# Cross-attention and a 4-bit FFN with LoRA on 8 cores: places shared in place, a deeper fetch, and GpSimd taken out of the FFN loop

## The chip, the cores and the metric

The kernel runs on the 8 cores of one Trainium2 chip. Each core computes two of the 16 batches on its own; nothing is exchanged between cores. The time is the device time of the slowest core in microseconds (us). The engines are called TensorE (PE), VectorE (DVE), ScalarE (ACT), GpSimd (POOL) and SyncE (SP); SP only issues DMAs here. A profile shows one execution on its slowest core.

## The reference, cut to what matters

```
x  (16,112,512)   ctx (16,375,512)   mask (16,112,375), all fp32
def xattn(h, mask, k_cache, v_cache, ...):      # h = layernorm(x)
    Q = h @ Wq.T + bq;  K_new = h @ Wk.T + bk;  V_new = h @ Wv.T + bv
    K = ctx with its last 112 rows replaced by K_new;  V the same with V_new
    return softmax(Q @ K.T / sqrt(512) + mask) @ V
def ffn(h, ...):                                # h = layernorm(x after attention)
    w_up   = ((w_up_q   - 7.5) * repeat(w_up_scale, 64)).T      # (512, 2048), int 0..15
    w_down = ((w_down_q - 7.5) * repeat(w_down_scale, 64)).T    # (2048, 512)
    hid = relu(h @ w_up + b_up + h @ up_lora_a @ up_lora_b)     # LoRA rank 16
    return hid @ w_down + b_down + hid @ down_lora_a @ down_lora_b
x = x + xattn(layernorm(x), ...);  x = x + ffn(layernorm(x), ...)
```

## The kernel before, in words

Everything is written by hand: each engine has one list of instructions in a fixed order, and semaphores make one engine wait for another. An engine that waits holds up all that stands behind the wait in its own list. This is what sets the order of work around the change.

Precision: a product of fp32 values is made of three passes of fp32r. Each operand is split into a high half (a copy to fp32r, done by ScalarE) and a low half (the value less its high half, a subtraction by VectorE or GpSimd). The passes are high by high, high by low, low by high (`PASSES`). So every weight has the steps "raw, real (dequantised), high, low".

Stages on a core, 224 rows (two batches of 112):
- x is normalised (`ln_*`), transposed (L699) and split. The weights of K, Q and V arrive in `w_stage`, are split, and the products of K (L752), Q and V (L693, in `product`) run. The Q product writes to two PSUM banks (`Q = (6, 7)`), so it waits for `q_low`.
- The raw keys of the context, `kctx_raw`, are split (`kctx_high` on ScalarE, `kctx_low` on GpSimd, L274), scores are computed (L770), the softmax is taken (`softmax_shift`, `exponentials`), and its result transposed (L706). `vctx_high`, `vctx_low` (L279), `v_evacuate`, `v_high`, `v_low` make the halves of V. `attend(b)` (L693 again) is the product with V; it waits for `p_lo`, `v_lo` and `vctx_lo`.
- `attended` (L560), `attended_stats`, GpSimd's `inv_root` (L270) and `y_apply` (L495) give the second normalised input; it is transposed and split into `zT` (`z_high` L397, `z_low` L577).
- The LoRA weights arrive in one load, `lora_raw`, 1440 KB. ScalarE copies the high halves (L389, L393), GpSimd subtracts the low ones (L291, L296), with its two `inv_root` for the second normalisation between them. The LoRA A weights are repeated four times to fill 128 columns. A product of z with LoRA A gives u (L793), which is copied and split as `u_stack` (L468, L616).
- The FFN loop has 16 turns, each for 128 of the 2048 hidden units. In turn n TensorE runs up(n) (L803, 12 matmuls, and L814 for LoRA B), then for the turn before `lora_down_a` (L822, 2) and `down` (L830, 6). ScalarE makes the hidden tile in `hidden(n)`: L424 the raw one, L425 its high half `hid_hi`. VectorE makes its low half, `hid_low` (L609). The last product, L845, adds LoRA B of the down side.

The weights of the loop: `q_raw` holds the 4-bit weights as int32, 512 KB for a turn, in 3 places; `w_real` has 2 places, `up_w` and `down_w` have 4. VectorE dequantises both halves of a turn (`dequantise_up` L589, `dequantise_down` L597) and subtracts for up (`up_low` L602); ScalarE copies the high halves (`up_high` L406, `down_high` L415); GpSimd subtracts for down (`down_low` L284), and does the LoRA lows and the bias of y (L324) between them. The orders in the loop, with AHEAD = 2:

```
VectorE, turn n:  dequantise_up(n+2); hid_low(n); dequantise_down(n+2); up_low(n+2)
ScalarE, turn n:  hidden(n); [n == 0: down_high(1)]; up_high(n+2); down_high(n+2)
GpSimd,  turn n:  down_low(n), and a LoRA low or a bias add in turns 1, 2, 3, 5, 7
```

Of the kernel before, what the change touches and what calls it, by code (L numbers as in the profile page):

```python
# [15 lines left out]
ALU = mybir.AluOpType  # L16
# [7 lines left out]
P = 128  # L24
# [25 lines left out]
WARM = (12, 0, 4, 7, 1, 2)  # L50
RAW_SLOTS, REAL_SLOTS, SPLIT_SLOTS, AHEAD = 3, 2, 4, 2


def build(nc, x, mask, ctx_k, ctx_v, w_qkv, cols, rows, scale_up, scale_down, lora, q_up_down, out):
    with ExitStack() as ctx:
# [35 lines left out]
        v_raw = m.sb("v_raw", [P, NB, VT, E], F32)  # L91
        v_split = [m.sb(f"v_split{h}", [P, NB, VT, E], F32R) for h in range(2)]
# [27 lines left out]
        wq_split = [m.sb(f"wq_split{h}", [P, KT, E], F32R) for h in range(2)]  # L120
        over = Map(split_at)
        up_w = [[over.sb(f"up_w{n}_{h}", [P, KT, P], F32R) for h in range(2)] for n in range(SPLIT_SLOTS)]
        down_w = [[over.sb(f"down_w{n}_{h}", [P, E], F32R) for h in range(2)] for n in range(SPLIT_SLOTS)]
        assert over.at <= m.at


        kctx_at = m.at
        kctx_raw = m.sb("kctx_raw", [P, NB, KT, CPAD], F32)
        over = Map(kctx_at)
        scale_up_sb = over.sb("scale_up_sb", [P, HT, P], F32)  # L130
        assert over.at <= m.at


# [764 lines left out]
```

## Time and profile before

| | us |
|---|---|
| median of 3 runs (lowest to highest) | 120.25 (119.64 to 120.47) |
| span of the profiled execution, slowest core (3) | 117.9 |
| spans of all cores in it | 114.1 to 117.9 |
| busy in it: TensorE / VectorE / ScalarE / GpSimd | 97.1 / 86.0 / 54.6 / 51.0 |

The span goes from a core's first to its last instruction in the one profiled execution; the time of a run also holds what lies around the span, so the two are compared with the difference kept. A busy time says how long an engine had work in hand, not that it set the pace. The chip moved 18.40 MB for this core, 156 GB/s over the span.

### The profile page before, as it was taken

How to read it: one execution, taken by the hardware profiler on the slowest of the kernel's cores; microseconds unless marked ns; L12 is line 12 of the kernel's file. 1: busy time of each engine (PE TensorE's matmuls, PEld its weight loads, DVE VectorE, ACT ScalarE, POOL GpSimd, SP SyncE). 2: the span in 40 equal slices, each digit the busy share in tenths (PEclk: the TensorE clock that was granted, in tenths of full speed). 3: DMA queues.
4: the chain of work that ended last, by engine and by line, in shares of the span. 5: the costliest groups of instructions: out<-in, count | busy, mean ns of one | idle time of the engine just before them, and what ended most of it. 6: DMA issues, size and time to landing. Idle time of an engine off the chain costs nothing.

```text
span 117.9 us, 1570 instructions; the slowest of 8 cores (114.1 to 117.9 us)
## 1 busy us (share of the span) xinstructions
PE 97.1 (82%) x556; PEld 77.8 (66%) x556; DVE 86.0 (73%) x123; ACT 54.6 (46%) x104; POOL 51.0 (43%) x42
## 2 busy tenths in 40 slices
PE   6969909999859792279985999989899999999960
PEld 2239909999547442059964777867578888888820
DVE  0577075465146987987699999999999999997260
ACT  4073189730483395131542644538255566664300
POOL 3030009700392069910199582874555555544000
PEclk9999997699999999555898699999999999999999
DMA  4898999979999882000470343762356655100004
GB/s 83 248 183 158 331 375 280 189 159 315 314 347 330 257 256 106 0 6 0 95 235 26 79 146 131 178 183 31 147 178 178 178 146 167 49 0 0 3 0 156
DMA packets 5991, 18.40 MB, mean 156 GB/s; under 512 B 800, under 2 KB 1024, under 8 KB 5728
## 3 DMA queue, kind: packets, MB, share of 16 engines
q1 hardware_dynamic: 5984, 18.31, 53.7%
q8 instruction: 4, 0.07, 0.2%
q14 instruction: 3, 0.02, 0.1%
HBM read 17.85 MB, written 0.46 MB: 155 GB/s over the span
## 4 chain that ended last, share of the span: by engine, by line
PE 28%; DMA 24%; DVE 19%; POOL 7%; issue 7%; ACT 6%; SPq 5%; DVEq 1%; POOLq 0%; ACTq 0%
DMA lora_raw<-in_lora 14%; PE ps L830 11%; PE ps L803 10%; DMA kctx_raw<-in_ctx_k 10%; DVE w_real L597 5%; DVE w_real L589 4%; POOL kT L274 4%; DVE hidT L609 4%; DVE x_norm L495 3%; DVE up_w L602 3%; PE ps L822 3%; POOL lora_b_up L291 2%; ACT hid_raw L424 2%; PE ps L793 2%; ACT hidT L425 1%
## 5 line engine op out<-in xcount | busy, mean ns | idle before, releaser
L284 POOL TENSOR_TENSOR down_w<-w_real,down_w 128x512 fp32r<-128x512 f32 x16 | 24.6, 1536 | 27.1 <-ACT down_w L415 26.9
L803 PEld LDWEIGHTS ps<-xT,up_w 128*128 128x128 f32 x192 | 24.9, 202 | 4.3 <-DVE up_w L602 3.2
L803 PE MATMUL ps<-xT,up_w 128*128 128x224 f32 x192 | 25.6, 285 | 1.4 <-DVE up_w L602 1.2
L830 PE MATMUL ps<-down_w,hidT 128*112 128x512 f32 x96 | 26.1, 409 | 0.0
L609 DVE TENSOR_TENSOR hidT<-hid_raw,hidT 128x224 fp32r<-128x224 f32 x16 | 15.7, 979 | 5.3 <-ACT hidT L425 5.3
L830 PEld LDWEIGHTS ps<-down_w,hidT 128*112 128x112 f32 x96 | 16.4, 183 | 3.9
L415 ACT ACTIVATE down_w<-w_real 128x512 fp32r<-128x512 f32 x16 | 10.1, 631 | 17.8 <-DVE w_real L597 17.8
L589 DVE SCALAR_TENSOR_TENSOR w_real<-q_raw,scale_up_sb 128x512 f32<-128x512 int32 x16 | 14.2, 885 | 0.6 <-DMA q_raw<-in_q_up_down 0.6
L602 DVE TENSOR_TENSOR up_w<-w_real,up_w 128x512 fp32r<-128x512 f32 x16 | 14.0, 879 | 0.0
L597 DVE SCALAR_TENSOR_TENSOR w_real<-q_raw,scale_down_sb 128x512 f32<-128x512 int32 x16 | 13.1, 816 | 0.0
L406 ACT ACTIVATE up_w<-w_real 128x512 fp32r<-128x512 f32 x16 | 10.1, 629 | 6.3 <-DVE w_real L589 6.3
L726 PE MATMUL ps<-zeros 128*128 128x512 bf16 x26 | 9.4, 511 | 1.1 <-POOL zeros L259 1.1
L693 PE MATMUL ps<-xT,wq_split 128*128 128x224 f32 x48 | 7.2, 323 | 3.2 <-DVE wq_split L512 3.2
L274 POOL TENSOR_TENSOR kT<-kctx_raw,kT 128x1056 fp32r<-128x1056 f32 x2 | 4.9, 2454 | 10.9 <-ACT kT L361 10.9
L822 PE MATMUL ps<-hidT,lora_a_down 128*128 128x224 f32 x32 | 7.7, 323 | 2.2 <-DVE hidT L609 2.2
L693 PEld LDWEIGHTS ps<-xT,wq_split 128*128 128x128 f32 x48 | 7.1, 239 | 3.4 <-DVE wq_split L512 3.4
L424 ACT ACTIVATE hid_raw<-ps,cols_sb 128x224 f32<-128x224 f32 x16 | 6.9, 432 | 3.7 <-PE ps L814 3.7
L279 POOL TENSOR_TENSOR v_split<-v_raw,v_split 128x1024 fp32r<-128x1024 f32 x2 | 4.7, 2380 | 8.7 <-ACT v_split L370 8.7
L699 PE MATMUL ps<-ident,x_norm 112*128 112x112 f32 x16 | 3.1, 336 | 6.3 <-DVE x_norm L495 6.3
L699 PEld LDWEIGHTS ps<-ident,x_norm 112*128 112x128 f32 x16 | 2.1, 174 | 8.2 <-DVE x_norm L495 6.7
L822 PEld LDWEIGHTS ps<-hidT,lora_a_down 128*128 128x128 f32 x32 | 5.0, 196 | 3.7 <-DVE hidT L609 2.9
L425 ACT ACTIVATE hidT<-ps,cols_sb 128x224 fp32r<-128x224 f32 x16 | 7.0, 439 | 0.0
(77 smaller groups left out, 132.1 us busy)
## 6 DMA issues: line engine op xcount, KB each, us to landing
q_raw<-in_q_up_down SPq DMA_DIRECT2D x16, 512.0 KB, 3.8
w_stage<-in_w_qkv SPq DMA_DIRECT2D x4, 512.0 KB, 11.4
lora_raw<-in_lora SPq DMA_DIRECT2D x1, 1440.0 KB, 16.5
kctx_raw<-in_ctx_k SPq DMA_DIRECT2D x2, 528.0 KB, 11.1
w_stage<-in_w_qkv SPq DMA_DIRECT2D x4, 256.0 KB, 5.0
v_raw<-in_ctx_v SPq DMA_DIRECT2D x2, 512.0 KB, 17.1
scale_up_sb<-in_scale_up SPq DMA_DIRECT2D x1, 1024.0 KB, 13.0
rows_sb<-in_rows SPq DMA_DIRECT2D x2, 256.0 KB, 16.7
```

The source lines that it names most:

```text
L274: pool.tensor_tensor(kT[1][:, b, :, S:KPAD], kctx_raw[:, b, :, :], raw(kT[0][:, b, :, S:KPAD]), ALU.subtract).then_inc(kctx_lo, 1)
L284: pool.tensor_tensor(down_w[n % SPLIT_SLOTS][1][:], w_real[:, n % REAL_SLOTS, 1, :], raw(down_w[n % SPLIT_SLOTS][0][:]), ALU.subtract).the ...
L406: act.activation(up_w[n % SPLIT_SLOTS][0][:].rearrange("p k h -> p (k h)"), w_real[:, n % REAL_SLOTS, 0, :], ACT.Copy).then_inc(up_hi, 1)
L415: act.activation(down_w[n % SPLIT_SLOTS][0][:], w_real[:, n % REAL_SLOTS, 1, :], ACT.Copy).then_inc(down_hi, 1)
L589: dve.scalar_tensor_tensor(w_real[:, n % REAL_SLOTS, 0, :].rearrange("p (k h) -> p k h", k=KT), q_raw[:, n % RAW_SLOTS, 0, :].rearrange("p ...
L597: dve.scalar_tensor_tensor(w_real[:, n % REAL_SLOTS, 1, :], q_raw[:, n % RAW_SLOTS, 1, :], -ZERO_POINT, scale_down_sb[:], ALU.add, ALU.mul ...
L602: dve.tensor_tensor(up_w[n % SPLIT_SLOTS][1][:].rearrange("p k h -> p (k h)"), w_real[:, n % REAL_SLOTS, 0, :], raw(up_w[n % SPLIT_SLOTS][ ...
L609: dve.tensor_tensor(hidT[1][:, n % 2, :], hid_raw[:, n % 2, :], raw(hidT[0][:, n % 2, :]), ALU.subtract).then_inc(hid_lo, 1)
L693: last = pe.matmul(dst, lhs(a, s), rhs(b, s), start=(s == 0 and (a, b) == PASSES[0]), stop=(s == steps - 1 and (a, b) == PASSES[-1]))
L803: pe.matmul(ps[:, HID[n % 2], 0:T], up_w[n % SPLIT_SLOTS][a][:, k, :], zT[b][:, k, :], start=(k == 0 and (a, b) == PASSES[0]), stop=False)
L822: mm = pe.matmul(ps[:, LORA_V, 0:T], lora_a_down[:, n, :, :, :].rearrange("p q j r -> p (q j r)"), hidT[b][:, n % 2, :], start=(n == 0 and ...
L830: mm = pe.matmul(ps[0:S, ACC[b], :], hidT[a][:, n % 2, rows_of(b)], down_w[n % SPLIT_SLOTS][c][:], start=(n == 0 and (a, c) == PASSES[0]), ...
```

## The change

It keeps what is computed and changes places, order and engines.

- Raw, dequantised and low halves of a loop weight share one place and are worked on in place (`Map.shared`); the same for the projection weights and V. The loop weights are fetched in pairs of turns, 1 MB for a load, into 7 places; the high halves have 8. All but the last pair are fetched without waiting for the loop. `w_real`, `w_stage`, `up_w` and `down_w` are gone.
- One high and one low step of 128x1024 for a turn instead of two of 128x512 (`weights_high`, `weights_low`), one `dequantise_down` of 128x1024 for a pair. AHEAD is 3.
- GpSimd does nothing after its two `inv_root` of the second normalisation. `down_low`, the LoRA lows and the bias of y go to VectorE.
- The LoRA load is issued after the K product and not after `kctx_low`. LoRA A weights are 32 columns wide; `u_stack` and `vl_stack` are filled by two copies in `stack_high`.
- The Q product has four PSUM banks. The exponentials go ahead of `vctx_high`, both transposes of the softmax ahead of the second V product; up(0) and up(1) run ahead of `lora_up(0)`.
- One more warming matmul (`WARM`), and some loads in another order.

```diff
-RAW_SLOTS, REAL_SLOTS, SPLIT_SLOTS, AHEAD = 3, 2, 4, 2
+PAIR_SLOTS, HIGH_SLOTS, AHEAD = 7, 8, 3
...
+            def shared(self, names, shape, dts):
+                at = self.at
+                tiles = []
+                for name, dt in zip(names, dts):
+                    self.at = at
+                    tiles.append(self.sb(name, shape, dt))
+                return tiles
...
+        pairs = [Map(at).shared((f"q_raw{i}", f"w_real{i}", f"w_lo{i}"), [P, 2, 2, E], (I32, F32, F32R))
+                 for i, at in enumerate(pair_at)]
+        highs = [Map(at).sb(f"w_hi{i}", [P, 2, E], F32R) for i, at in enumerate(high_at)]
...
-        Q, P_T, HID = (6, 7), (6, 7), (6, 7)
+        Q, P_T, HID = (6, 7, 0, 1), (6, 7), (6, 7)
...
SP:
             sp.dma_start(scale_down_sb[:], scale_down).then_inc(s_scale, 16)
-            sp.wait_ge(kctx_hi, NB)
-            sp.wait_ge(kctx_lo, NB)
             sp.dma_start(scale_up_sb[:], scale_up).then_inc(s_scale, 16)
+            def load_q(i):
+                if i in (2, 3):
+                    sp.wait_ge(qproj, KT)
+                elif i == 4:
+                    sp.wait_ge(kctx_hi, NB)
+                    sp.wait_ge(kctx_lo, NB)
+                elif i in (5, 6):
+                    sp.wait_ge(vproj, NB)
+                elif i >= PAIR_SLOTS:
+                    sp.wait_ge(down_done, 2 * (i - PAIR_SLOTS) + 2)
+                slot = i % PAIR_SLOTS
+                sp.dma_start(pairs[slot][0][:].rearrange("p n w e -> p n (w e)"),
+                             q_up_down[2 * i:2 * i + 2].rearrange("n p w e -> p n (w e)")).then_inc(s_q[slot], 16)
             load_q(0)
-            sp.wait_ge(wk_lo, KT)
-            sp.wait_ge(wq_lo, 2)
+            sp.wait_ge(kproj, KT)
             sp.dma_start(lora_raw[:], lora).then_inc(s_lora, 16)
             load_q(1)
GpSimd, after kctx_low and vctx_low:
-            a_low(1, lora_a_up, LORA_A_UP, KT)
-            b_low(2, lora_b_up, 0, LORA_B_UP, quarter)
-            inv_root(NB)
-            b_low(2, lora_b_up, 1, LORA_B_UP, quarter)
-            inv_root(NB + 1)
-            for n in range(HT):
-                down_low(n)
...
+            for b in range(NB):
+                inv_root(NB + b)
ScalarE:
+            def weights_high(n):
+                if n >= HIGH_SLOTS:
+                    act.wait_ge(down_done, n - HIGH_SLOTS + 1)
+                elif n == 2:
+                    act.wait_ge(scored, NB)
                 act.wait_ge(up_real, n + 1)
+                act.wait_ge(down_real, n // 2 + 1)
+                act.activation(flat(w_high(n)[:]), flat(w_real(n)), ACT.Copy).then_inc(w_hi, 1)
+            def stack_high(stack, bank, done):
+                first, third = slice(0, 2 * R), slice(4 * R, 6 * R)
+                act.activation(stack[first, :], ps[first, bank, 0:T], ACT.Copy).then_inc(done, 1)
+                act.wait_ge(done, 1)
+                act.activation(stack[third, :], raw(stack[first, :]), ACT.Copy).then_inc(done, 1)
...
             for b in range(NB):
+                exponentials(b)
+            for b in range(NB):
                 vctx_high(b)
-            for b in range(NB):
-                exponentials(b)
             p_high(0)
             v_high(0)
             p_high(1)
+            weights_high(0)
             v_high(1)
-            up_high(0)
             act.wait_ge(s_lora, 16)
... (LoRA A up, B up in two halves, A down, B down)
+            weights_high(1)
             for b in range(NB):
                 z_high(b)
-            up_high(1)
             act.wait_ge(u_done, 1)
+            stack_high(u_stack, LORA_U, u_hi)
+            weights_high(2)
             for n in range(HT):
                 hidden(n)
-                if n == 0:
-                    down_high(1)
                 if n + AHEAD < HT:
-                    up_high(n + AHEAD)
-                    down_high(n + AHEAD)
+                    weights_high(n + AHEAD)
VectorE:
+            def dequantise_down(i):
+                raw_tile, real, _ = pairs[i % PAIR_SLOTS]
+                dve.wait_ge(s_q[i % PAIR_SLOTS], 16 * (i // PAIR_SLOTS) + 16)
+                dve.scalar_tensor_tensor(real[:, :, 1, :], raw_tile[:, :, 1, :], -ZERO_POINT,
+                                         scale_down_sb[:].unsqueeze(1).broadcast_to([P, 2, E]),
+                                         ALU.add, ALU.mult).then_inc(down_real, 1)
+            def weights_low(n):
+                dve.wait_ge(w_hi, n + 1)
+                dve.tensor_tensor(flat(w_low(n)), flat(w_real(n)), raw(flat(w_high(n)[:])),
+                                  ALU.subtract).then_inc(w_lo, 1)
...
+            p_low(0)
             v_evacuate(0)
-            p_low(0)
+            p_low(1)
+            dequantise_up(0)
             v_low(0)
-            dequantise_up(0)
+            dequantise_down(0)
             v_evacuate(1)
-            p_low(1)
+            weights_low(0)
             v_low(1)
-            dequantise_down(0)
+            dequantise_up(1)
... (attended, attended_stats, y_apply for both batches, as before)
-            dequantise_up(1)
+            a_low(lora_a_up, LORA_A_UP, KT, a_up_hi, a_up_lo)
             for b in range(NB):
                 z_low(b)
-            for n in range(AHEAD):
-                up_low(n)
+            b_low(lora_b_up, LORA_B_UP, 0, H // 4, b_up_hi, 1, b_up_lo)
+            weights_low(1)
             dve.wait_ge(u_hi, 1)
             stack_low(u_stack, LORA_U, u_lo)
+            a_low(lora_a_down, LORA_A_DOWN, HT, a_down_hi, a_down_lo)
+            dequantise_up(2)
             dequantise_down(1)
             for n in range(HT):
-                if n + AHEAD < HT:
-                    dequantise_up(n + AHEAD)
+                ahead = n + AHEAD
                 hid_low(n)
-                if n + AHEAD < HT:
-                    dequantise_down(n + AHEAD)
-                    up_low(n + AHEAD)
+                if ahead - 1 < HT and n > 0:
+                    weights_low(ahead - 1)
+                if ahead < HT:
+                    dequantise_up(ahead)
+                    if ahead % 2 == 0:
+                        dequantise_down(ahead // 2)
+                if n == 0:
+                    weights_low(2)
+                elif n in (1, 4, 6):
+                    b_low(lora_b_up, LORA_B_UP, {1: 1, 4: 2, 6: 3}[n], H // 4, b_up_hi, 1 + (n > 1), b_up_lo)
+                elif n in (8, 9):
+                    add_bias(n - 8)
+                elif n == 10:
+                    b_low(lora_b_down, LORA_B_DOWN, 0, E, b_down_hi, 1, b_down_lo)
TensorE:
             v_product(0)
             p_transpose(0)
+            p_transpose(1)
             v_product(1)
-            p_transpose(1)
...
-            for n in range(HT):
-                up(n)
-                if n > 0:
-                    lora_down_a(n - 1)
-                    down(n - 1)
+            up(0)
+            up(1)
+            lora_up(0)
+            lora_up(1)
+            for n in range(1, HT):
+                if n > 1:
+                    up(n)
+                    lora_up(n)
+                lora_down_a(n - 1)
+                down(n - 1)
```

## Rows read from the trace of the kernel before

**Rows 1.** Span and granted TensorE clock of the slowest core.

```profile
core 3: 117.9 us, clock 0.928
```

**Rows 2.** The page's row of GB/s, one number for each 2.95 us.

```profile
GB/s 83 248 183 158 331 375 280 189 159 315 314 347 330 257 256 106 0 6 0 95 235 26 79 146 131 178 183 31 147 178 178 178 146 167 49 0 0 3 0 156
```

**Rows 3.** Time line, start and duration first: first hidden tile, fourteenth, last product.

```profile
57.52 0.44 ACT L425 ACTIVATE hidT<-ps,cols_sb 128x224 fp32r<-128x224 f32 x1
...
104.94 0.44 ACT L425 ACTIVATE hidT<-ps,cols_sb 128x224 fp32r<-128x224 f32 x1
...
113.18 0.69 PE L845 MATMUL ps<-lora_b_down,vl_stack 128*112 128x512 f32 x2
```

**Rows 4.** Time line of one late turn of the loop; idle time before in brackets.

```profile
88.76 1.54 POOL L284 TENSOR_TENSOR down_w<-w_real,down_w 128x512 fp32r<-128x512 f32 x1 [1.66 <-ACT down_w L415]
...
88.92 0.44 ACT L425 ACTIVATE hidT<-ps,cols_sb 128x224 fp32r<-128x224 f32 x1
...
89.39 1.17 DVE L609 TENSOR_TENSOR hidT<-hid_raw,hidT 128x224 fp32r<-128x224 f32 x1 [0.23 <-ACT hidT L425]
...
90.47 0.68 DVE L597 SCALAR_TENSOR_TENSOR w_real<-q_raw,scale_down_sb 128x512 f32<-128x512 int32 x1
...
91.25 0.63 ACT L415 ACTIVATE down_w<-w_real 128x512 fp32r<-128x512 f32 x1 [1.36 <-DVE w_real L597]
...
91.78 0.43 ACT L424 ACTIVATE hid_raw<-ps,cols_sb 128x224 f32<-128x224 f32 x1
...
92.11 0.44 ACT L425 ACTIVATE hidT<-ps,cols_sb 128x224 fp32r<-128x224 f32 x1
```

**Rows 5.** Chain that ended last, one late turn: start, us, what.

```profile
100.34 0.37 PE ps L822 x2
100.71 1.39 PE ps L830 x6
102.10 1.33 PE ps L803 x12
103.43 0.11 PE ps L814
```

**Rows 6.** Time line of VectorE in the loop, around 72 us.

```profile
71.96 0.38 DVE L609 TENSOR_TENSOR hidT<-hid_raw,hidT 128x224 fp32r<-128x224 f32 x1
...
72.26 0.68 DVE L597 SCALAR_TENSOR_TENSOR w_real<-q_raw,scale_down_sb 128x512 f32<-128x512 int32 x1
...
72.86 0.68 DVE L602 TENSOR_TENSOR up_w<-w_real,up_w 128x512 fp32r<-128x512 f32 x1
```

**Rows 7.** Groups by line and form up to 56 us: count, busy us, mean ns.

```profile
L512 DVE SCALAR_TENSOR_TENSOR wv_split<-w_stage,wv_split 128x1024 fp32r<-128x1024 f32 x2 | 2.4, 1216 | 0.0
...
L351 ACT ACTIVATE wv_split<-w_stage 128x1024 fp32r<-128x1024 f32 x2 | 2.1, 1061 | 0.8 <-DMA w_stage<-in_w_qkv 0.6
```

**Rows 8.** Time line of VectorE: the first dequantisation.

```profile
37.42 0.69 DVE L589 SCALAR_TENSOR_TENSOR w_real<-q_raw,scale_up_sb 128x512 f32<-128x512 int32 x1 [0.64 <-DMA q_raw<-in_q_up_down]
```

**Rows 9.** Time line from attend(1) to the split of u.

```profile
40.20 2.32 PE L693 MATMUL ps<-v_split,pT 128*112 128x512 f32 x9 [0.74 <-issue]
...
42.64 0.75 DVE L560 SCALAR_TENSOR_TENSOR y<-ps,inv_sum,x_in 112x512 f32<-112x512 f32 x1
...
44.37 0.16 DVE L491 TENSOR_SCALAR var_eps<-mean_var 112x1 f32<-112x1 f32 x1
...
46.29 0.61 POOL L270 TENSOR_TENSOR rstd<-var_eps,minus_half 112x1 f32<-112x1 f32 x1
...
46.94 3.78 DVE L495 TENSOR_SCALAR x_norm<-y,mean_var,rstd 112x512 f32<-112x512 f32 x1 [0.45 <-POOL rstd L270]
...
52.40 0.62 DVE L577 TENSOR_TENSOR xT<-ps,xT 128x448 fp32r<-128x448 f32 x1 [0.54 <-ACT xT L397]
...
54.51 0.36 ACT L468 ACTIVATE u_stack<-ps 128x224 fp32r<-128x224 f32 x1 [1.62 <-PE ps L793]
```

**Rows 10.** Time line of TensorE: one down product early in the loop.

```profile
64.39 2.76 PE L830 MATMUL ps<-down_w,hidT 128*112 128x512 f32 x6
```

More of the change, by code:

```diff
@@ L124, in build, with projection @@
-        assert over.at <= m.at
+        scale_up_sb = m.sb("scale_up_sb", [P, HT, P], F32)
+        def projection(name):
+            raw_tile, low = m.shared((f"{name}_raw", f"{name}_lo"), [P, KT, E], (F32, F32R))
+            return raw_tile, [m.sb(f"{name}_hi", [P, KT, E], F32R), low]
+        wk_at = m.at
+        wk_raw, wk_split = projection("wk")
+        lora_raw = Map(wk_at).sb("lora_raw", [P, LORA_COLS], F32)
+        wq_at = m.at
+        wq_raw, wq_split = projection("wq")
+        wv_at = m.at
@@ L139, in build @@
[L139 to L140 removed]
+        pair_bytes, high_bytes = 4 * 4 * E, 4 * 2 * E
+        m.at = max(m.at, kT_at + 6 * high_bytes)
+        own_at = m.at
+        pair_at = [own_at, own_at + pair_bytes, wq_at, wq_at + pair_bytes, kctx_at,
+                   wv_at, wv_at + pair_bytes]
+        m.at += 2 * pair_bytes
+        high_at = [m.at, m.at + high_bytes] + [kT_at + i * high_bytes for i in range(6)]
+        m.at += 2 * high_bytes
@@ L143, in build, with w_low, w_high, w_part @@
+        def w_low(n):
+            return pairs[n // 2 % PAIR_SLOTS][2][:, n % 2, :, :]
+        def w_high(n):
+            return highs[n % HIGH_SLOTS]
+        def w_part(h, n, which):
+            return (w_high(n), w_low(n))[h][:, which, :]
         ps = ctx.enter_context(nc.psum_tensor("ps", [P, 8, 512], F32))
@@ L610, in hid_low, with b_low, a_low @@
                                   ALU.subtract).then_inc(hid_lo, 1)
+            def b_low(tile, at, i, n, high, needed, done):
+                dve.wait_ge(high, needed)
+                part = tile[P // 2:P, i * n:(i + 1) * n]
+                dve.tensor_tensor(part, lora_raw[P // 2:P, at + i * n:at + (i + 1) * n], raw(part),
+                                  ALU.subtract).then_inc(done, 1)
+            def a_low(tile, at, tiles, high, done):
+                dve.wait_ge(high, 1)
+                dve.tensor_tensor(tile[:, :, 1, :], lora_raw[:, at:at + tiles * R].rearrange("p (t r) -> p t r", r=R),
+                                  raw(tile[:, :, 0, :]), ALU.subtract).then_inc(done, 1)
             def stack_low(stack, bank, done):
+                first = slice(0, 2 * R)
                 for quadrant in (1, 3):
                     part = slice(quadrant * 2 * R, (quadrant + 1) * 2 * R)
-                    dve.tensor_tensor(stack[part, :], ps[part, bank, 0:T], raw(stack[part, :]),
+                    dve.tensor_tensor(stack[part, :], ps[first, bank, 0:T], raw(stack[first, :]),
                                       ALU.subtract).then_inc(done, 1)
```

289 lines of the change are left out of this document (103 added, 186 removed).

## The prediction, made before the result

> **What bounds the kernel now.** First the spans: the slowest core, 3, took 117.9 us [rows 1]; the median of the timed runs is 120.25, so some 2.35 us lie around the span, and I carry every difference in span over to the median as it is. Then the chain of work that ended last, which splits the run in three. Up to some 41 us loads arrive one after the other, near 300 GB/s in most slices [rows 2]. From there to 57.96 us, where the first hidden tile is ready (start of L425 57.52 + 0.44 [rows 3]), attention, the second normalisation and the start of the FFN form one line of dependent steps. From 57.96 to 113.18, where the last LoRA product starts [rows 3], runs the FFN loop of 16 turns: 55.2 us.
>
> What bounds the loop is read in the time line of one late turn [rows 4], not in busy shares. hidT high (L425) ends at 89.36; hid_low (L609) runs 89.39 to 90.56, beside GpSimd's down_low; dequantise_down (L597) ends at 91.15; down_high (L415), which ScalarE sat idle for (1.36 us, released by L597), starts at 91.25; L424 at 91.78, L425 at 92.11. So 92.11 - 88.92 = 3.19 us a turn is a circle: ScalarE cannot start hidden(n+1) before down_high(n+2), that waits for VectorE's dequantisation of the same turn, and that stands in VectorE's order behind hid_low(n), which waits for hidden(n). TensorE's own work in a turn, from the chain, is 1.39 + 1.33 + 0.11 us and 0.22 for the two LoRA A products when nothing holds them (0.37 here, with a wait for hid_low) [rows 5]: 3.05 us, just below the circle.
>
> **The change, part by part.**
>
> GpSimd leaves the loop. It cost VectorE time: hid_low takes 1.17 us beside it [rows 4] and 0.38 when it is idle, with the next instruction 0.30 after its start [rows 6]. In the old order of work the circle would shrink by 0.78, to 2.4, and TensorE's 3.05 would be the bound. But the order changes too.
>
> The new circle. In turn n VectorE now runs hid_low(n), weights_low(n+2), dequantise_up(n+3) and, when n+3 is even, dequantise_down for the whole pair. ScalarE runs hidden(n) and then weights_high(n+3), which waits on up_real and down_real, so on the two dequantisations of this same turn; only then comes hidden(n+1). Fetching 7 pairs ahead doesn't help: the data are there, the dequantisation isn't issued earlier. The terms:
> - release and hid_low to the next start: 0.03 + 0.30 [rows 6].
> - weights_low, 128x1024. No such subtraction is in the trace. Its nearest row is the 128x1024 L512 at 1.22 us [rows 7], which fits L602's 0.68 for 512 [rows 6] plus 512 columns at (1.22 - 0.68). Start to start, 512 columns take 0.60 (72.26 to 72.86 [rows 6]), so 1024 take 1.14. Bounds: 1.14 and two single ones, 1.36. I take 1.14.
> - dequantise_up, 0.68 to its end; if a pair dequantisation follows, 0.60 to its start and 1.22 for that (as L512).
> - weights_high, 128x1024: 1.06 [rows 7]; ScalarE's next instruction started 0.53 after the start of one with 512 [rows 4], so 0.97 here with the same slope, after 0.10 from VectorE's end to ScalarE's start (91.15 to 91.25).
> - hidden: 0.33 from L424 to L425 and 0.44 [rows 4].
> Even n: 0.03 + 0.30 + 1.14 + 0.68 + 0.10 + 0.97 + 0.77 = 3.99. Odd n: 0.60 in place of 0.68, and 1.22 more: 5.13. Mean 4.56 against 3.19 now. The same sum for the old order, with 1.08 from hid_low's start to L597's, gives 0.03 + 1.08 + 0.68 + 0.10 + 0.53 + 0.77 = 3.19, as measured.
>
> The loop. Turn 0 has weights_low(2) behind dequantise_up(3), so it costs 0.03 + 0.30 + 0.68 + 0.10 + 0.97 + 0.77 = 2.85. Turns 1 to 12 are six odd (30.8) and six even (23.9). From hid_hi(0) to hid_hi(13) that is 57.6 us; now it is 47.4 (57.96 to 104.94 + 0.44 [rows 3]). Then no weights are left and TensorE sets the pace: 0.41 to hid_low(13)'s end, LoRA A and down(13) 1.61, up(15) 1.44, then twice 1.61: 6.7 us to the end of down(15), now 7.8 (105.38 to 113.18). Sum 64.3 against 55.2: **+9.1 us**.
>
> What hides in the loop. Three b_lows, the LoRA b_down low and two bias adds (0.68 each, the 512 columns of L602) move from GpSimd to VectorE at turns 1, 4, 6, 8, 9, 10. They stand behind the dequantisations, while ScalarE does weights_high and hidden, 1.84 us in which VectorE waits. Behind them is only hid_low(n+1). Cost nothing; without that cover 6 x 0.6 = 3.6 us. The merged high halves save ScalarE 0.1 a turn, which is in the sum. The 32-column LoRA A weights leave the moving side, 224 columns, as it was. vl_stack's two copies (some 0.4 each) and lows run under down(15), 1.39. SP's later wait is one, on down_done for pair 7, early in the loop: nothing. What would be late next, if the circle were cut, is TensorE.
>
> Before the loop. The DVE now has dequantise_up(0) ahead of v_low(0), and dequantise_down(0) and weights_low(0) ahead of v_low(1); weights_high(0) is ahead of v_high(1) on ScalarE. So both attend products hang on the landing T of the first pair of q. Now q tile 0 lands at 37.4 (VectorE waits 0.64 for it [rows 8]) behind the same loads; the pair is 0.52 MB more, 1.6 us at the 330 GB/s of that slice. SP no longer stops for kctx_low before it queues scale_up, which may win back part of the weak slices at 20 to 26 us (189 and 159 GB/s [rows 2]); I take 0.7 of it. T = 38.3, between 37.4 and 39.0. From T, by VectorE's order: dequantise_up(0) and v_low(0) 1.25; dequantise_down(0) to T + 2.5; weights_high(0) T + 2.6 to 3.6; weights_low(0) to T + 4.8; v_low(1) to T + 5.5; attend(1) 2.44 from its start to attended(1) (40.20 to 42.64 [rows 9]): T + 8.0. attended(1) and its sums 1.89 (42.64 to 44.37 + 0.16): T + 9.9. GpSimd's root 0.61 [rows 9] with nothing else queued there: T + 10.6. Now it stands behind the LoRA lows, and y_apply(1) (L495) takes 3.78 beside GpSimd [rows 9]. Alone it lies between 0.75 (L560, the same size) and that; with GpSimd empty I take 0.75: T + 11.4. Transposes, z_high and z_low as now (L495's end 50.72 to 53.02 [rows 9]): T + 13.7. Then on VectorE b_low 0.60, weights_low(1) 1.14, stack_low(u), two subtractions of 224 columns, 0.8 once the LoRA U product (L468, which reads it, starts at 54.51, 2.1 after z_low(1)'s start at 52.40) and a copy of 0.4 are past, a_low 0.34, dequantise_up(2) 0.60, dequantise_down(1) 1.22: T + 18.5; weights_high(2) and hidden(0) 0.10 + 0.97 + 0.77: T + 20.35 = 58.65. Two copies of u_stack instead of one lie under VectorE's line. The new up(1) ahead of lora_up(0) ends before that (some T + 19, were all of it at half clock). LoRA, 1.47 MB, lands by T + 4.6, its five copies and weights_high(1) end by T + 9.0, ahead of z_high(0): the early load isn't on the path. exponentials ahead of vctx_high brings the softmax forward, and four banks for Q spare q_low waits, but both end in the wait for T. So hid_hi(0) comes at 58.65 instead of 57.96: **+0.7 us**. What the normalisation gains is spent on attend(1) and on the longer line to hidden(0).
>
> Sum: 0.7 + 9.1 = +9.8 us, span 127.7 and time 120.25 + 9.8 = **130.0 us**.
>
> **The rivals.**
> - A, faster: the circle doesn't close, since ScalarE finds each tile dequantised when it gets there, and TensorE is the bound. Then from hid_hi(0) 0.41 + 16 x 1.61 + 14 x 1.44 = 46.3 us remain to down(15)'s end, against 55.2 now; with the 0.7 that is -8.2: 112.0 (114.6 with 0.37 for LoRA A). It decides as soon as a turn of the circle is under 3.05. For it: GpSimd gone, every pair loaded. Against it: up_real of turn n is issued behind hid_low(n), and the same sum gives the old turn to 0.01. Chance 0.10, the part of it within 1% being 0.02.
> - B, much slower: TensorE, idle a third of each turn, loses its clock. It did once: early in the loop the six products of one down took 2.76 us [rows 10] instead of the 1.39 of the chain. At half clock a turn of TensorE is 6.1 us. While it is below 4.56 on average it costs nothing, and a busy TensorE got its clock back in this trace; at half clock three quarters of the time a turn is 5.3, +0.75 x 13 = +10: 140. Chance 0.10. The Trainium skill, TensorE: Matmul & The Clock Gate, in its section on HAM oscillation, says that a loop which makes TensorE wait between groups of matmuls can drop to the half clock again in every turn. By that rule 16 x 3.1 + 14 x 2.9 at half clock would follow hid_hi(0), 26 us above my sum.
> - C, less slow: the first pair lands far earlier because SP never stops, T = 35 or less. Then attention is no longer held by it and the 3.3 us come off: 126.7. Against it the load stretch is nearly full. Chance 0.10.
>
> **How the numbers follow.** The forecast, 130.0 with 128 to 134.5 as its own spread (T -0.9 to +0.7; weights_low at 1.36 instead of 1.14 gives +3; some turns at a lower clock), has 0.70. 125 to 135.5 takes in C and leaves out A, most of B. A change of less than 1%, some 1.2 us, can't be told from none here: faster 0.08, same 0.02, slower 0.90.
>
> **What would show it.** In the profile after: in the loop L425 of successive turns some 4.0 and 5.1 us apart by turns; ScalarE idle before weights_high, released by VectorE's dequantisation, in every turn; hid_low at 0.38; TensorE with 1 to 2 us of waits for hid_low a turn; attend(1) starting some 5.5 us after the first dequantisation. The forecast is wrong if weights_high starts straight after hidden, if turns are all near 3.1, or if the first pair is not what VectorE waits for at 37 to 39 us.

## The result, and the profile after

The changed kernel takes 131.18 us (median of 4 runs, 130.75 to 132.12), the kernel before 120.03 (4 runs, 119.64 to 120.47) on the same chip: a ratio of 1.093, 95% interval 1.088 to 1.098. Forecast were 130.0, within 125.0 to 135.5. Some executions of a kernel fall in a slower state with a lower granted clock: the ratios and their intervals here leave these out (in the call of e5 to e8 they rest on 6 of 13 runs of the kernel before), the medians do not, and the profiled executions of e4 and e8 were such ones. The profiled execution's slowest core is now core 7 with 129.5 us; it was core 3 with 117.9 [rows 1].

The page after has, for the slowest core, busy times and the costliest groups (count, busy us, mean ns, then the idle time ahead of them and what ended it):

```profile
PE 98.9 (76%) x557; PEld 79.1 (61%) x557; DVE 76.6 (59%) x124; ACT 52.5 (41%) x90; POOL 13.1 (10%) x17
...
L388 ACT ACTIVATE w_hi<-w_real 128x1024 fp32r<-128x1024 f32 x16 | 16.9, 1058 | 43.3 <-DVE w_real L575 28.9
...
L586 DVE TENSOR_TENSOR hidT<-hid_raw,hidT 128x224 fp32r<-128x224 f32 x16 | 6.3, 392 | 24.0 <-ACT hidT L397 24.0
L581 DVE TENSOR_TENSOR w_lo<-w_real,w_hi 128x1024 fp32r<-128x1024 f32 x16 | 19.5, 1219 | 0.6 <-ACT w_hi L388 0.6
...
L826 PE MATMUL ps<-hidT,lora_a_down 128*32 128x224 f32 x32 | 6.4, 282 | 14.7 <-DVE hidT L586 14.7
```

VectorE is busy for 9 us less than before and GpSimd for 38 less, and the kernel is slower. Three engines wait in a ring: ScalarE ahead of weights_high (L388) for VectorE's dequantisation, VectorE ahead of hid_low (L586) for ScalarE's hidden tile, TensorE ahead of LoRA A (L826) for hid_low.

Two turns of the loop in the time line after, those that start with the fourth and the fifth hidden tile (start and duration first). This answers to [rows 4]:

```profile
71.26 0.44 ACT L397 ACTIVATE hidT<-ps,cols_sb 128x224 fp32r<-128x224 f32 x1
...
71.73 0.39 DVE L586 TENSOR_TENSOR hidT<-hid_raw,hidT 128x224 fp32r<-128x224 f32 x1 [1.80 <-ACT hidT L397]
...
72.04 1.22 DVE L581 TENSOR_TENSOR w_lo<-w_real,w_hi 128x1024 fp32r<-128x1024 f32 x1
...
73.18 0.68 DVE L567 SCALAR_TENSOR_TENSOR w_real<-q_raw,scale_up_sb 128x512 f32<-128x512 int32 x1
...
73.78 1.22 DVE L575 SCALAR_TENSOR_TENSOR w_real<-q_raw,scale_down_sb 128x1024 f32<-128x1024 int32 x1
...
75.09 1.06 ACT L388 ACTIVATE w_hi<-w_real 128x1024 fp32r<-128x1024 f32 x1 [3.39 <-DVE w_real L575]
...
76.06 0.43 ACT L396 ACTIVATE hid_raw<-ps,cols_sb 128x224 f32<-128x224 f32 x1
76.39 0.44 ACT L397 ACTIVATE hidT<-ps,cols_sb 128x224 fp32r<-128x224 f32 x1
...
77.30 0.39 PE L826 MATMUL ps<-hidT,lora_a_down 128*32 128x224 f32 x2 [1.88 <-DVE hidT L586]
...
79.02 1.06 ACT L388 ACTIVATE w_hi<-w_real 128x1024 fp32r<-128x1024 f32 x1 [2.19 <-DVE w_real L567]
...
80.31 0.44 ACT L397 ACTIVATE hidT<-ps,cols_sb 128x224 fp32r<-128x224 f32 x1
```

Read it as a circle: hid_low, weights_low, the two dequantisations, weights_high, hidden, each starting about where the one before ends. 76.39 - 71.26 = 5.13 us with the pair dequantisation, 80.31 - 76.39 = 3.92 without. This pattern holds on all eight cores and over turns 1 to 12 (5.11 to 5.15 and 3.92 to 3.98).

Ahead of the loop, this answers to [rows 8] and [rows 9]:

```profile
38.72 0.69 DVE L567 SCALAR_TENSOR_TENSOR w_real<-q_raw,scale_up_sb 128x512 f32<-128x512 int32 x1 [1.76 <-DMA q_raw<-in_q_up_down]
...
39.33 0.68 DVE L519 TENSOR_TENSOR v_lo<-v_raw,v_hi 128x512 fp32r<-128x512 f32 x1
...
40.11 0.74 PE L697 MATMUL ps<-v_hi,pT 128*112 128x512 f32 x1 [3.43 <-issue]
...
43.47 0.69 DVE L519 TENSOR_TENSOR v_lo<-v_raw,v_hi 128x512 fp32r<-128x512 f32 x1
...
47.78 0.75 DVE L535 SCALAR_TENSOR_TENSOR y<-ps,inv_sum,x_in 112x512 f32<-112x512 f32 x1 [1.23 <-PE ps L697]
...
50.57 0.55 DVE L470 TENSOR_SCALAR x_norm<-y,mean_var,rstd 112x512 f32<-112x512 f32 x1 [0.45 <-POOL rstd L296]
...
59.41 0.44 ACT L397 ACTIVATE hidT<-ps,cols_sb 128x224 fp32r<-128x224 f32 x1
...
124.75 0.69 PE L853 MATMUL ps<-lora_b_down,vl_stack 128*112 128x512 f32 x2
```

VectorE waits for the first pair of q until 38.7 us; TensorE, 3.43 us idle before attend(0), waits with it, since v_low(0) stands behind the first dequantisation (39.33 to 40.01, attend(0) from 40.11). hid_hi(0) is at 59.85, the last product at 124.75.

### The profile page after: what moved, and what is told of

The parts are those of the page before. It is cut to its first block and busy times, and to the rows that moved or that the text cites. A ratio compares the mean times of both kernels' runs of the same rounds, so it can differ in the third digit from the quotient of the medians.

```text
span 129.5 us, 1473 instructions; the slowest of 8 cores (125.7 to 129.5 us)
## 1 busy us (share of the span) xinstructions
PE 98.9 (76%) x557; PEld 79.1 (61%) x557; DVE 76.6 (59%) x124; ACT 52.5 (41%) x90; POOL 13.1 (10%) x17
## 3 DMA queue, kind: packets, MB, share of 16 engines
q1 hardware_dynamic: 5856, 18.31, 46.8%
## 5 line engine op out<-in xcount | busy, mean ns | idle before, releaser
L388 ACT ACTIVATE w_hi<-w_real 128x1024 fp32r<-128x1024 f32 x16 | 16.9, 1058 | 43.3 <-DVE w_real L575 28.9
L833 PE MATMUL ps<-w_hi,hidT 128*112 128x512 f32 x64 | 25.1, 434 | 0.0
L809 PE MATMUL ps<-xT,w_hi 128*128 128x224 f32 x128 | 24.3, 291 | 0.0
L809 PEld LDWEIGHTS ps<-xT,w_hi 128*128 128x128 f32 x128 | 22.5, 209 | 2.0 <-DVE w_lo L581 0.2
L586 DVE TENSOR_TENSOR hidT<-hid_raw,hidT 128x224 fp32r<-128x224 f32 x16 | 6.3, 392 | 24.0 <-ACT hidT L397 24.0
L581 DVE TENSOR_TENSOR w_lo<-w_real,w_hi 128x1024 fp32r<-128x1024 f32 x16 | 19.5, 1219 | 0.6 <-ACT w_hi L388 0.6
L809 PE MATMUL ps<-xT,w_lo 128*128 128x224 f32 x64 | 18.4, 288 | 0.0
L826 PE MATMUL ps<-hidT,lora_a_down 128*32 128x224 f32 x32 | 6.4, 282 | 14.7 <-DVE hidT L586 14.7
L833 PEld LDWEIGHTS ps<-w_hi,hidT 128*112 128x112 f32 x64 | 12.4, 194 | 3.3
L833 PE MATMUL ps<-w_lo,hidT 128*112 128x512 f32 x32 | 14.0, 436 | 0.0
L809 PEld LDWEIGHTS ps<-xT,w_lo 128*128 128x128 f32 x64 | 13.3, 208 | 0.0
L826 PEld LDWEIGHTS ps<-hidT,lora_a_down 128*32 128x32 f32 x32 | 2.9, 114 | 16.5 <-DVE hidT L586 12.8
L575 DVE SCALAR_TENSOR_TENSOR w_real<-q_raw,scale_down_sb 128x1024 f32<-128x1024 int32 x8 | 9.7, 1217 | 0.0
## 6 DMA issues: line engine op xcount, KB each, us to landing
q_raw<-in_q_up_down SPq DMA_DIRECT2D x8, 1024.0 KB, 23.9
```

Source lines behind the costliest of these rows:

```text
L388: act.activation(flat(w_high(n)[:]), flat(w_real(n)), ACT.Copy).then_inc(w_hi, 1)
L575: dve.scalar_tensor_tensor(real[:, :, 1, :], raw_tile[:, :, 1, :], -ZERO_POINT, scale_down_sb[:].unsqueeze(1).broadcast_to([P, 2, E]), ALU ...
L581: dve.tensor_tensor(flat(w_low(n)), flat(w_real(n)), raw(flat(w_high(n)[:])), ALU.subtract).then_inc(w_lo, 1)
L586: dve.tensor_tensor(hidT[1][:, n % 2, :], hid_raw[:, n % 2, :], raw(hidT[0][:, n % 2, :]), ALU.subtract).then_inc(hid_lo, 1)
L809: pe.matmul(ps[:, HID[n % 2], 0:T], w_part(a, n, 0)[:, k * P:(k + 1) * P], zT[b][:, k, :], start=(k == 0 and (a, b) == PASSES[0]), stop=False)
L826: mm = pe.matmul(ps[0:2 * R, LORA_V, 0:T], lora_a(lora_a_down, n), hidT[b][:, n % 2, :], start=(n == 0 and b == 0), stop=(n == HT - 1 and ...
```

## The experiments

Times are medians, compared with runs of the kernel before in the same call (120.48 us for e1 to e4, 120.65 for e5 to e8, 119.94 for e9 and e10). "Less than the changed kernel" is less than 131.18, a difference of medians of two calls, between which the kernel before moved by up to 0.7 us.

**e1: the dequantisations ahead of hid_low.**

```diff
+                if ahead < HT:
+                    dequantise_up(ahead)
+                    if ahead % 2 == 0:
+                        dequantise_down(ahead // 2)
                 hid_low(n)
                 if ahead - 1 < HT and n > 0:
                     weights_low(ahead - 1)
-                if ahead < HT:
-                    dequantise_up(ahead)
-                    if ahead % 2 == 0:
-                        dequantise_down(ahead // 2)
```

> The changed kernel, with VectorE's order in a turn of the loop as its only edit: the dequantisations of turn n+3 stand ahead of hid_low(n), not behind weights_low(n+2). All of VectorE's work stays. Theory 1 (the circle through hid_low, weights_low, dequantise, weights_high, hidden sets 3.9 and 5.1 us a turn): the circle is open, TensorE's 3.05 us a turn is the bound, and from hid_hi(0) to the end of down(15) 46.3 us remain instead of 65.0 (59.8 to 124.8): 18.5 less, 112.5 us (111 to 115). Theory 2 (VectorE has too much to do since it took over GpSimd's work): same instructions, so no gain, 130 to 132. Theory 3 (TensorE's clock falls and TensorE is the bound): 125 or more, with turns over 4 us.

Measured: 116.5 us, 0.961 of before (0.951 to 0.972), 14.7 us less than the changed kernel with the same instructions, and 1.5 above the expected range. Time line of ScalarE (core 2), three turns:

```profile
79.70 0.44 ACT L397 ACTIVATE hidT<-ps,cols_sb 128x224 fp32r<-128x224 f32 x1
...
82.40 0.45 ACT L396 ACTIVATE hid_raw<-ps,cols_sb 128x224 f32<-128x224 f32 x1 [0.98 <-PE ps L818]
82.74 0.44 ACT L397 ACTIVATE hidT<-ps,cols_sb 128x224 fp32r<-128x224 f32 x1
...
85.78 0.44 ACT L397 ACTIVATE hidT<-ps,cols_sb 128x224 fp32r<-128x224 f32 x1
```

Turns are 3.04 us, ScalarE now waits for TensorE's up product (L818), and TensorE has no idle time in 75 to 87 us. So the order closed the circle; the load of VectorE (theory 2) and the clock (theory 3) did not set the time of the changed kernel. The gain falls 3.8 short of the 18.5 expected. 2.5 of it lie at the start of the loop: 46.8 us from the first to the last hidden tile, where the first turn of 1.6 and fourteen of 3.05 would make 44.3; the third tile comes 5.6 us after the second. e6 looks at that. Another 0.9 is the first tile, at 60.72 instead of 59.85 on the slowest cores. That is not the edit: VectorE's first dequantisation, which waits for the first pair of q, starts at 39.55 instead of 38.72 there, and 1.2 us later as a mean of the eight cores.

**e2: the dequantisations between hid_low and weights_low.**

```diff
                 hid_low(n)
-                if ahead - 1 < HT and n > 0:
-                    weights_low(ahead - 1)
                 if ahead < HT:
                     dequantise_up(ahead)
                     if ahead % 2 == 0:
                         dequantise_down(ahead // 2)
+                if ahead - 1 < HT and n > 0:
+                    weights_low(ahead - 1)
```

> The changed kernel with the dequantisations between hid_low(n) and weights_low(n+2). Theory 1: the circle stays closed but loses weights_low's 1.14 us: even turns 2.85 and odd ones 3.99 us, mean 3.42, above TensorE's 3.05. Turns 1 to 12 take 41.0 instead of 54.3: 117.5 us (116 to 119), with L397 some 2.9 to 3.1 and 4.0 us apart by turns. Theory 2 (load of VectorE) and theory 3 (clock): no gain, 129 to 132. If only the closing of the circle mattered and not its length, it would stay near 131.

Measured: 119.21 us, 0.986 (0.980 to 0.993). Time line of ScalarE (core 0):

```profile
80.03 1.06 ACT L388 ACTIVATE w_hi<-w_real 128x1024 fp32r<-128x1024 f32 x1 [2.37 <-DVE w_real L575]
...
81.32 0.44 ACT L397 ACTIVATE hidT<-ps,cols_sb 128x224 fp32r<-128x224 f32 x1
82.87 1.06 ACT L388 ACTIVATE w_hi<-w_real 128x1024 fp32r<-128x1024 f32 x1 [1.11 <-issue]
...
84.16 0.44 ACT L397 ACTIVATE hidT<-ps,cols_sb 128x224 fp32r<-128x224 f32 x1
```

84.16 - 81.32 = 2.84 us for the even turn, forecast 2.85; odd ones are 3.99 to 4.10, forecast 3.99. The circle's length is the sum of its members: 1.14 us out of it is 1.1 out of each turn. The total is 1.7 above what was expected, 0.2 outside the range, and 12.0 below the changed kernel. The first hidden tile comes 1.1 us later than in the changed kernel (mean of the eight cores), though nothing ahead of it was edited.

**e3: attention not behind the first pair of q.**

```diff
 VectorE
             p_low(1)
-            dequantise_up(0)
             v_low(0)
-            dequantise_down(0)
             v_evacuate(1)
-            weights_low(0)
             v_low(1)
-            dequantise_up(1)
+            dequantise_up(0)
+            dequantise_down(0)
...
             y_apply(1)
+            weights_low(0)
+            dequantise_up(1)
 ScalarE
-            weights_high(0)
             v_high(1)
+            weights_high(0)
...
-            weights_high(1)
             for b in range(NB):
                 z_high(b)
+            weights_high(1)
```

> The changed kernel, loop untouched; ahead of it the two v_lows stand before dequantise_up(0), dequantise_down(0) and weights_low(0) on VectorE, v_high(1) before weights_high(0) and z_high before weights_high(1) on ScalarE. Theory 1 (attend hangs on the landing of the first pair of q, and then on the line of dequantisation and split): attend(1) starts at some 40 us instead of 44.2, hid_hi(0) comes 3 to 4.5 us earlier, and the loop keeps its length: 127.3 us (126 to 129). Rival (the line from LoRA's landing at 42.8 us over ScalarE's five copies to z_high sets hid_hi(0) anyway): under 1 us gained, 130 to 132.

Measured: 128.51 us, 1.064 (1.058 to 1.071): 2.7 less than the changed kernel, where 3.8 was expected. The loop is the same, with turns of 5.1 and 3.9 to 4.0. The first hidden tile comes at 55.4 instead of 58.0 us as a mean of the eight cores. On core 0, the slowest here, the time line of VectorE and GpSimd shows part of what is missing:

```profile
36.73 1.49 DVE L519 TENSOR_TENSOR v_lo<-v_raw,v_hi 128x512 fp32r<-128x512 f32 x1
...
41.87 0.75 DVE L535 SCALAR_TENSOR_TENSOR y<-ps,inv_sum,x_in 112x512 f32<-112x512 f32 x1
```

```profile
32.93 4.74 POOL L305 TENSOR_TENSOR v_lo<-v_raw,v_hi 128x1024 fp32r<-128x1024 f32 x2 [9.77 <-ACT v_hi L350]
```

v_low(0), now early, falls beside GpSimd's vctx_low and takes 1.49 us instead of 0.68; and dequantise_down(0) now stands ahead of attended(0), at 41.87.

**e4: both orders together.** The edits of e1 and e3.

> Both reorderings together. Theory 1: the two gains add, 18.5 + 3.8: 109 us (107 to 112), faster than the kernel before the change by some 9%. Rival: with the loop bound by TensorE the earlier start is lost to its lower clock at the start of the loop or to late loads of q: 112 to 114.

Measured: 112.22 us, 0.927 (0.919 to 0.935). e1's edit gives 14.7 alone and 16.3 on top of e3; e3's gives 2.7 alone and 4.3 on top of e1. So the gains add, but the sum stands at the rival's figure of 112 to 114, 0.2 outside the range of theory 1: most of the shortfall is again at the start of the loop, where the third hidden tile comes 4.6 to 5.7 us after the second on all eight cores.

**e5: the kernel before with down_low on VectorE, nothing else.**

```diff
 GpSimd
             for n in range(HT):
-                down_low(n)
 VectorE
                 hid_low(n)
+                if n == 0:
+                    down_low(1)
                 if n + AHEAD < HT:
                     dequantise_down(n + AHEAD)
                     up_low(n + AHEAD)
+                    down_low(n + AHEAD)
```

(and down_low(0) ahead of the split of u)

> The kernel before the change, with one part of the change alone: the 16 down_lows move from GpSimd to VectorE, behind up_low of the same turn. The old order with dequantise_down right behind hid_low stays, and GpSimd keeps the LoRA lows and the two bias adds. Theory 1 (what costs time in the change is the order, not the move off GpSimd): hid_low falls from 1.17 to 0.39 us, the circle to some 2.4 us, and turns from the eighth on come at 3.05 us instead of 3.2; the early turns, 3.3 to 4.3 us before, fall to some 3.1 to 3.6. 55.2 us of loop become 48 to 51: 113 to 117 us, I take 115. Theory 2 (VectorE can't carry the down weights as well): slower than 120.

Measured: 114.37 us, 0.952 (0.945 to 0.960). Late turns take 2.96 us against 3.2 before; three turns beside the LoRA lows and bias adds that GpSimd kept take 4.04. In a late turn hid_low takes 0.38 us, and TensorE has no idle time (6.00 us busy of 6.00, from 85 to 91 us). Taking down_low away from GpSimd is a gain of 4.8% by itself, some 5.7 us, and VectorE carries it.

**e6: the first hidden tile ahead of the third weights.** On top of e4:

```diff
 ScalarE
             stack_high(u_stack, LORA_U, u_hi)
+            hidden(0)
             weights_high(2)
             for n in range(HT):
-                hidden(n)
+                if n > 0:
+                    hidden(n)
 VectorE
             dequantise_down(1)
+            hid_low(0)
             for n in range(HT):
 ...
-                hid_low(n)
+                if n > 0:
+                    hid_low(n)
```

> As e4, and hidden(0) ahead of weights_high(2) on ScalarE, hid_low(0) ahead of dequantise_up(3) on VectorE. In e4 TensorE sits idle for 3.6 us before the first LoRA A product of the loop, then runs down(0) and up(2) at half clock, so the third hidden tile is 4.5 to 5.6 us behind the second. Theory 1: the idle time falls to some 1.7 us and part of the half clock goes: 109.5 us (108.5 to 110.5) against e4's 112.2. Rival: the end of that stretch is weights_low(2) behind dequantise_down(1) whichever comes first, so the wait only moves: 111.5 to 112.5.

Measured: 110.45 us, 0.920 (0.901 to 0.939), 1.8 less than e4 and 1.4 less than e7, which ran in the same call; at the top of what was expected. Of the row PEclk of the profile's page, the clock that TensorE was granted (tenths of full speed, 40 slices of the span), first e4 and then e6:

```profile
PEclk9999999997699999999975599999999999999999
```

```profile
PEclk9999997559999999985589999999999999999999
```

A slice is 2.8 us in e4 (span 111.3) and 2.7 in e6 (108.9). In e4 the second low stretch is slices 20 to 22 counted from 0, 56 to 64 us. In TensorE's time line of that core it holds the first products of the loop, behind an idle time of 3.56 us:

```profile
57.76 0.55 PE L826 MATMUL ps<-hidT,lora_a_down 128*32 128x224 f32 x2 [3.56 <-DVE hidT L586]
58.11 0.63 PE L833 MATMUL ps<-w_hi,hidT 128*112 128x512 f32 x1
...
63.79 0.40 PE L833 MATMUL ps<-w_hi,hidT 128*112 128x512 f32 x1
```

A down product of 0.40 us takes 0.63 there. In e6 the low stretch is slices 17 to 20, 46 to 57 us, ahead of the first LoRA A product at 57.30, whose wait is 1.28 us, and the loop runs at the full clock from there. It is so on every core: in e4 all eight cores are at half clock for some us after that product, in e6 none is. The third hidden tile comes 5.8 to 6.4 us after the first, in e4 6.2 to 7.3, and the first itself at 54.2 instead of 55.6 (mean of the eight cores).

e6 changes the order and the clock at once. What the clock costs by itself is seen where cores with one list of instructions differ. In e7 (below), whose start of the loop is e4's, core 5 waits the same 3.56 us before its first LoRA A product but keeps the full clock, and its third hidden tile comes 3.51 us after the second; on the six cores that go to half clock in the loop it takes 4.3 to 5.6. In e9 core 2 is such a core: 3.51 us, against 4.6 to 5.6 on the seven others. So the half clock costs 0.8 to 2.1 us there, and a wait of 3.56 us did not bring it every time.

**e7: the fetch as it was.** On top of e4:

```diff
+            sp.wait_ge(kctx_hi, NB)
+            sp.wait_ge(kctx_lo, NB)
             sp.dma_start(scale_up_sb[:], scale_up).then_inc(s_scale, 16)
...
-                elif i in (5, 6):
-                    sp.wait_ge(vproj, NB)
-                elif i >= PAIR_SLOTS:
-                    sp.wait_ge(down_done, 2 * (i - PAIR_SLOTS) + 2)
+                if i >= 4:
+                    sp.wait_ge(down_done, 2 * (i - 4) + 2)
...
             load_q(0)
+            sp.wait_ge(wk_lo, KT)
+            sp.wait_ge(wq_lo, 2)
             sp.wait_ge(kproj, KT)
```

> As e4, but SP's waits of before are back (scale_up after kctx_low, the LoRA load after the splits of Wk and Wq), and pairs of q are fetched four ahead instead of seven. Theory 1 (neither the early LoRA load nor the depth is on the path, every dequantisation of the loop finds its data): 112.2 us, within 0.7 of e4. Rival (the early loads are what brings attention and z forward): 114 or more, with VectorE waiting for q in the loop.

Measured: 111.84 us, 0.932 (0.925 to 0.939), as e4 within what can be told. With the orders of e4, the early loads and three of the seven places are worth nothing.

**e8: the old kernel's circle opened by order alone.**

```diff
-                hid_low(n)
                 if n + AHEAD < HT:
                     dequantise_down(n + AHEAD)
+                hid_low(n)
+                if n + AHEAD < HT:
                     up_low(n + AHEAD)
```

> The kernel before the change with dequantise_down(n+2) ahead of hid_low(n) and nothing else; GpSimd keeps all its work. Theory 1 (the circle sets the old loop too, at 3.2 us): it opens, late turns fall to TensorE's 3.05, early ones are held by VectorE's instructions beside GpSimd: 1 to 3 us less, 118 us (117 to 119.3). Rival (VectorE's slowing by GpSimd and not the circle sets the old loop): no change, 119.5 to 121.

Measured: 120.92 us, 1.008 (1.002 to 1.013): no gain, so the expectation fell. Late turns are 3.21 us as before. Time line of one (core 3):

```profile
92.95 0.63 ACT L415 ACTIVATE down_w<-w_real 128x512 fp32r<-128x512 f32 x1 [1.07 <-DVE w_real L597]
...
93.66 1.86 POOL L284 TENSOR_TENSOR down_w<-w_real,down_w 128x512 fp32r<-128x512 f32 x1 [1.35 <-ACT down_w L415]
...
93.68 0.68 DVE L589 SCALAR_TENSOR_TENSOR w_real<-q_raw,scale_up_sb 128x512 f32<-128x512 int32 x1
...
94.28 1.78 DVE L597 SCALAR_TENSOR_TENSOR w_real<-q_raw,scale_down_sb 128x512 f32<-128x512 int32 x1
...
95.99 0.38 DVE L609 TENSOR_TENSOR hidT<-hid_raw,hidT 128x224 fp32r<-128x224 f32 x1
...
96.16 0.63 ACT L415 ACTIVATE down_w<-w_real 128x512 fp32r<-128x512 f32 x1 [1.07 <-DVE w_real L597]
```

Another circle has taken its place: down_high (L415) releases GpSimd's down_low, which runs to 95.52; VectorE's dequantise_down beside it lasts until 96.06 (1.78 instead of 0.68), and releases the next down_high. Its length is again 3.21. What GpSimd delays has only moved from hid_low to L597, and early in the loop one turn takes 7 to 8 us. There is a second way to read this turn: VectorE has no idle time left in it (12.80 us busy of 12.80, from 86.5 to 99.3; the kernel before has 11.89 of 12.80 in late turns). Its four instructions (L589, L597, L609, L602), from start to start 0.60, 1.71, 0.30 and 0.60, make 3.21 too. Both readings need the 1.78 of L597, so GpSimd is in either; which of them holds the turn was not separated.

**e9: the dequantisations in their place, but for one turn later.**

```diff
                 hid_low(n)
-                if ahead - 1 < HT and n > 0:
+                if ahead - 1 < HT:
                     weights_low(ahead - 1)
-                if ahead < HT:
-                    dequantise_up(ahead)
-                    if ahead % 2 == 0:
-                        dequantise_down(ahead // 2)
-                if n == 0:
-                    weights_low(2)
+                if ahead + 1 < HT:
+                    dequantise_up(ahead + 1)
+                    if ahead % 2 == 1:
+                        dequantise_down((ahead + 1) // 2)
```

(and dequantise_up(3) ahead of the loop)

> The changed kernel with VectorE's dequantisations left behind hid_low(n) and weights_low(n+2), but one turn further ahead: turn n dequantises n+4, where ScalarE in turn n wants n+3. Theory 1 (what costs is that weights_high waits for a dequantisation of its own turn, not where VectorE has it): the circle is open as in e1, turns of 3.05 us, 116 us (114.5 to 117.5). Rival (the place behind hid_low is what costs, whichever tile it is for): 125 to 131, turns alternating near 4 and 5 us.

Measured: 115.69 us, 0.965 (0.956 to 0.973). Turns are 3.04. The place in the list is the same as in the changed kernel; what matters is whether the instruction that ScalarE waits for belongs to its own turn.

**e10: e9's distance with the orders of e3 and e6.**

> e9's distance together with e3's order ahead of the loop and e6's early hidden(0). All that is known to be on the path is taken out, so it should equal e6 (110.45) or be a little under: 110 us (109 to 111). Rival (the first hidden tiles wait for weights_low(2), which stands behind one more dequantisation here): 111 to 113.

Measured: 110.33 us, 0.920 (0.912 to 0.927). The same as e6, and the fastest here by a hair. In both TensorE has next to no idle time in the loop (23.9 us busy of 24, from 70 to 94 us), and VectorE hardly more (23.8): there is little left to gain by order.

## Why the prediction was right, point by point

- **The circle.** Shown. Forecast 3.99 and 5.13 us, measured 3.92 to 3.98 and 5.11 to 5.15; turn 0 forecast 2.85, measured 2.80. From hid_hi(0) to hid_hi(13) forecast 57.6, measured 57.4. weights_low of 128x1024, which was in no row, is 1.22 long and 1.14 from start to start, as taken. e1, e2 and e9 show the mechanism from three sides: opened by order, shortened, opened by distance.
- **The end of the loop.** Here a term was too small. Forecast 6.7 us from hid_hi(13), measured 7.5 (117.24 to 124.75). TensorE's granted clock over 113 to 117 us was 0.63 of full speed. Of the chain that ended last (start, us, what):

```profile
114.14 2.54 PE ps L833 x6
116.67 1.76 PE ps L809 x12
...
118.55 0.21 PE ps L826 x2
```

  Here down(12) took 2.54 us instead of 1.39 and up(14) 1.76 instead of 1.33, so TensorE came to LoRA A for tile 13 at 118.55, where hid_low(13) was due at 117.65. So rival B's mechanism is there, worth about 0.8 us and not 10: the two low stretches before it left the turns of the circle at 3.9 and 5.1 us. By the Trainium skill, page TensorE: Matmul & The Clock Gate, section HAM oscillation, a loop that makes TensorE wait between groups of matmuls can fall to the half clock in every turn; the prediction weighed that at 26 us. The trace differs: the clock is low in three stretches of the loop only (0.50 over 60 to 64 and 0.72 over 64 to 68, 0.79 over 84 to 92, 0.63 over 113 to 117), and full in the other windows up to 113.
- **Landing of the first pair.** Forecast T = 38.3, measured 38.7 on the slowest core; 36.1 to 38.7 over the cores.
- **Ahead of the loop.** Here a term was mis-sized. hid_hi(0) was forecast at T + 20.35 and came at T + 21.1. attended(1) started at T + 9.1, forecast T + 8.0: attend(1) was priced at 2.44 from [rows 9], at full clock. TensorE had been idle for 3.43 us before attend(0) and had the half clock over 40 to 45 us (0.61 over 45 to 46, full from 46), and attend(1), from v_low(1)'s end at 44.16 to 47.78, took 3.6. y_apply(1), taken at 0.75, was 0.55. Of the start's +1.9 us on the slowest core (57.96 to 59.85) 0.7 was forecast; 0.4 of the rest is the landing, 0.8 this line.
- **What hides.** The b_lows and bias adds on VectorE cost nothing in the circle: turns 1, 4, 6, 8, 9 and 10 are as long as the others. The depth of the fetch and the early LoRA load were costed at nothing; e7 shows it for e4's orders.
- **The sum.** Forecast +9.8 us (0.7 ahead of the loop, 9.1 in it). In the profiled executions +11.6: +1.9 and +9.7. In the medians +11.15: the 2.35 us around the span, which the prediction carried over, were 1.8 in the profiled execution after. So the time is nearer to the forecast (1.2 us) than the span is (1.8 us), and that part is luck.
- **Rival A** had the right bound for another kernel: with the circle open, TensorE's 3.05 is the turn (3.04 in e1, e4 and e9). Its total of 112.0 left out the start of the loop: e1 takes 116.5. And it is not what this change does.
- **GpSimd in the old loop.** The prediction took 0.78 us for hid_low without GpSimd beside it, with TensorE as the bound in the old order. e5 bears out both: hid_low 0.38 instead of 1.17, late turns 2.96 with TensorE never idle, 4.8% in all. That order alone would do the same beside GpSimd was the expectation of e8, not of the prediction, and e8 shows that it doesn't.

## What to carry to other kernels

Where two engines hand a tile back and forth in fixed order, write down for each wait in a turn which instruction of which turn releases it. If the chain closes within one turn, its members' durations add up to the turn, whatever the busy shares say, and deeper buffers or less work outside the chain don't help; moving the producer one turn ahead does. The same change, with its dequantisations one turn earlier, attention not queued behind a load and the first hidden tile ahead of the third weights (e10), is 8% faster than the kernel it started from instead of 9% slower. More than half of these 8% needs nothing else of the change: e5 gets 5% from the old kernel by moving down_low off GpSimd alone.

## What the runs showed of the hardware beyond that

- Work beside GpSimd on VectorE is not slowed evenly: 128x512 subtractions and dequantisations of 0.68 us take 1.5 to 1.8 while GpSimd has one of its own, and end just after it (v_low(0) in e3, L597 in e8), but L589 in e8, which starts 0.02 us after down_low, takes its 0.68. Moving the VectorE instruction only picks which one is held (e8). The Trainium skill, page SBUF — State Buffer, section SBUF: two separate sides, describes the port pair that the two engines share as an exclusive lock: the one that starts first has it for the whole instruction, the other waits. The trace agrees for L597, which ends 0.54 us after GpSimd's down_low; L589, by the recorded starts the second by 0.02 us, was not held.
- TensorE's clock can cost a kernel 0.8 to 2.1 us at one place (e6, the comparison of cores in e7 and e9): in e4 an idle time of 3.56 us was followed by down(0) and up(2) at the half clock, and as TensorE has no idle time in the turns after that, nothing makes up for it. The same idle time left the full clock on core 5 in e7 and on core 2 in e9. Shortening it (e6) went with 1.8 us less, part of which is the earlier first tile.
